# Cross-attention on eight cores: scores and query projection as plain fp32 products of one copy of each operand, instead of fp32r products of high and low parts

### Which function is being tuned?

```python
mu  = mean(x, axis=(1, 2));  var = var(x, axis=(1, 2))       # x, context: (64 samples, 64 channels, 256)
xn  = (x - mu) * rsqrt(var + 1e-5) * gamma[None, :, None] + beta[None, :, None]
q   = einsum('oc,ncs->nos', Wq, xn) + bq                     # 8 heads of 64 channels
k,v = split(einsum('od,nds->nos', Wkv, context) + bkv)
att = softmax(einsum('nhqc,nhkc->nhqk', q * 64**-0.25, k * 64**-0.25))
y   = einsum('nhqk,nhkc->nhqc', att, v)
out = x + einsum('co,nos->ncs', Wo, y) + bo                  # everything float32
```

### What was edited?

One copy of each operand is kept in fp32. A projection is one fp32 product over 64 rows (the half alternates with the pair of heads), and scores are one fp32 product for each query tile and head. The roundings on ScalarE and the differences on VectorE and GpSimd are gone; ScalarE's copy out of PSUM now frees the ring bank.

```diff
-        qk_high, qk_low = sb("qk_high", [P, H, CK], F32R), sb("qk_low", [P, H, CK], F32R)
-        x_parts = sb("x_parts", [P, B, S], F32R)
-
-
-
-        t_high, t_low = sb("t_high", [P, HP, B, S], F32R), sb("t_low", [P, HP, B, S], F32R)
-        ctx_high, ctx_low = sb("ctx_high", [P, B, K], F32R), sb("ctx_low", [P, B, K], F32R)
+        qk = sb("qk", [P, H, CK])
+
+
+
+        t = sb("t", [P, HP, B, S])
...
-                pe.wait_ge(x_low_ready, n + 1)
-                for part in (qk_high, qk_low):
-                    mm = pe.matmul(ring_bank(item)[:, :], part[:, 2 * hp:2 * hp + 2, :], x_parts[:, PAIR * n:PAIR * n + PAIR, :],
-                                   start=(part is qk_high), stop=(part is qk_low))
-                mm.then_inc(filled(item), 1)
+                pe.wait_ge(xhat_ready, PAIR * n + PAIR)
+                r = C * (hp % 2)
+                pe.matmul(ring_bank(item)[:, :], qk[r:r + C, 2 * hp:2 * hp + 2, :], xhat[r:r + C, PAIR * n:PAIR * n + PAIR, :],
+                          start=True, stop=True).then_inc(filled(item), 1)
...
             def scores(k):
                 s, hp = divmod(k, HP)
                 wait_copied(pe, ("t", s // PAIR, hp))
-                pe.wait_ge(ctx_low_ready, s // PAIR + 1)
+                if s < PAIR:
+                    pe.wait_ge(ctx_first_loaded, 16)
+                else:
+                    pe.wait_ge(ctx_rest_loaded, 16)
                 if k == 1:
                     pe.wait_ge(out_bias_ready, 1)
                 if k >= SCORE_SLOTS:
                     pe.wait_ge(exp_ready, k - SCORE_SLOTS + 1)
 
-                terms = ((t_high, ctx_high), (t_high, ctx_low), (t_low, ctx_high))
                 for qt in range(QT):
-                    for n, (t, keys) in enumerate(terms):
-                        for o in range(2):
-                            r = C * o
-                            mm = pe.matmul(score_banks[k % SCORE_SLOTS][:, o, K * qt:K * qt + K],
-                                           t[r:r + C, hp, s, P * qt:P * qt + P], keys[r:r + C, s, :],
-                                           start=(n == 0), stop=(n == len(terms) - 1))
+                    for o in range(2):
+                        r = C * o
+                        mm = pe.matmul(score_banks[k % SCORE_SLOTS][:, o, K * qt:K * qt + K],
+                                       t[r:r + C, hp, s, P * qt:P * qt + P], ctx_sb[r:r + C, s, :], start=True, stop=True)
                 mm.then_inc(scored, 1)
...
-            def round_query_key():
+            def copy_query_key():
                 wait_filled(act, ("qk",))
-                act.copy(qk_high[:, :, :].rearrange("r h c -> r (h c)"), ring_bank(("qk",))[:, :]).then_inc(qk_high_ready, 1)
+                act.copy(qk[:, :, :].rearrange("r h c -> r (h c)"), ring_bank(("qk",))[:, :]).then_inc(copied(("qk",)), 1)
...
-            def round_queries(item):
+            def copy_queries(item):
                 wait_filled(act, item)
                 n, hp = item[1:]
                 if n == 0 and hp == 0:
                     act.wait_ge(d_ready, 1)
-                act.activation(t_high[:, hp, PAIR * n:PAIR * n + PAIR, :], ring_bank(item)[:, :], ACT.Identity,
-                               bias=d_col[:, hp:hp + 1]).then_inc(t_high_ready, 1)
-
-            def round_context(n):
-
-                if n == 0:
-                    act.wait_ge(ctx_first_loaded, 16)
-                else:
-                    act.wait_ge(ctx_rest_loaded, 16)
-                act.copy(ctx_high[:, PAIR * n:PAIR * n + PAIR, :], ctx_sb[:, PAIR * n:PAIR * n + PAIR, :]
-                         ).then_inc(ctx_high_ready, 1)
...
-            def round_normal(n):
-
-                act.wait_ge(xhat_ready, PAIR * n + PAIR)
-                act.copy(x_parts[:, PAIR * n:PAIR * n + PAIR, :], xhat[:, PAIR * n:PAIR * n + PAIR, :]).then_inc(x_high_ready, 1)
...
-            round_context(0)
-            round_normal(0)
-            round_query_key()
+            copy_query_key()
             for hp in range(3):
-                round_queries(("t", 0, hp))
+                copy_queries(("t", 0, hp))
             exponentials(0)
-            round_queries(("t", 0, 3))
+            copy_queries(("t", 0, 3))
             copy_output_value()
             for i in range(STEPS + 3):
                 if i + 1 < STEPS:
                     exponentials(i + 1)
-                n, j = divmod(i, PAIR_STEPS)
-                if j == 1 and n + 1 < B // PAIR:
-                    round_context(n + 1)
-                if j == 2 and n + 1 < B // PAIR:
-                    round_normal(n + 1)
                 if i - 2 in SHARED_COPIES:
                     copy_turned(i - 2)
                 if 3 <= i:
                     copy_mix(i - 3)
                 for item in extras(i):
...
-            def low_normal(n):
-
-                samples = slice(PAIR * n, PAIR * n + PAIR)
-                dve.wait_ge(x_high_ready, n + 1)
-                dve.tensor_tensor(x_parts[C:P, samples, :], xhat[C:P, samples, :], x_parts[C:P, samples, :], ALU.subtract
-                                  ).then_inc(x_low_ready, 1)
-
-            def low_query_key():
-
-                dve.wait_ge(qk_high_ready, 1)
-                dve.tensor_tensor(qk_low[:, :, :].rearrange("r h c -> r (h c)"), ring_bank(("qk",))[:, :],
-                                  qk_high[:, :, :].rearrange("r h c -> r (h c)"), ALU.subtract).then_inc(copied(("qk",)), 1)
...
-            def low_queries(item):
-
-                n, hp = item[1:]
-                dve.wait_ge(t_high_ready, HP * n + hp + 1)
-                samples = slice(PAIR * n, PAIR * n + PAIR)
-                dve.scalar_tensor_tensor(out=t_low[:, hp, samples, :].rearrange("r s q -> r (s q)"), in0=ring_bank(item)[:, :],
-                                         scalar=d_col[:, hp:hp + 1],
-                                         in1=t_high[:, hp, samples, :].rearrange("r s q -> r (s q)"),
-                                         op0=ALU.add, op1=ALU.subtract).then_inc(copied(item), 1)
...
             normalise(0)
-            low_normal(0)
-            low_query_key()
             query_bias()
             dve.wait_ge(x_rest_loaded, 16)
             channel_moments(range(PAIR, PAIR + 3))
-            low_queries(("t", 0, 0))
             output_bias()
-            low_queries(("t", 0, 1))
             channel_moments(range(PAIR + 3, PAIR + 5))
             row_max(0)
-            low_queries(("t", 0, 2))
             row_max(1)
             reciprocal(0)
             channel_moments(range(PAIR + 5, B))
             join_moments(rest)
-            low_queries(("t", 0, 3))
...
-                if 1 <= i <= STEPS:
-                    for item in extras(i - 1):
-                        low_queries(item)
...
-                if i % PAIR_STEPS == 2 and i // PAIR_STEPS + 1 < B // PAIR:
-                    low_normal(i // PAIR_STEPS + 1)
...
-            def low_context(n):
-                samples = slice(PAIR * n, PAIR * n + PAIR)
-                pool.wait_ge(ctx_high_ready, n + 1)
-                pool.tensor_tensor(ctx_low[:, samples, :], ctx_sb[:, samples, :], ctx_high[:, samples, :], ALU.subtract
-                                   ).then_inc(ctx_low_ready, 1)
-
             pool.wait_ge(minus_half_ready, 1)
             inverse_root(*NORMS[0])
-            low_context(0)
             for k in range(STEPS - 1):
                 divide(k)
                 if k == 1:
                     inverse_root(*NORMS[1])
-                n, j = divmod(k, PAIR_STEPS)
-                if j == 1 and n + 1 < B // PAIR:
-                    low_context(n + 1)
```

More of the change, by code:

```diff
@@ L24 @@
 F32 = mybir.dt.float32
-F32R = mybir.dt.float32r
 ALU = mybir.AluOpType
@@ L165, in build @@
         beta_ready, x_centred_ready = sem("beta_ready"), sem("x_centred_ready")
-        xhat_ready, x_high_ready, x_low_ready = sem("xhat_ready"), sem("x_high_ready"), sem("x_low_ready")
-        qk_high_ready = sem("qk_high_ready")
+        xhat_ready = sem("xhat_ready")
         blocks_cleared, d_summed, d_ready = sem("blocks_cleared"), sem("d_summed"), sem("d_ready")
         out_bias_summed, out_bias_ready = sem("out_bias_summed"), sem("out_bias_ready")
-        t_high_ready, ctx_high_ready, ctx_low_ready = sem("t_high_ready"), sem("ctx_high_ready"), sem("ctx_low_ready")
         scored, max_ready, exp_ready = sem("scored"), sem("max_ready"), sem("exp_ready")
@@ L414, in round_queries @@
                     act.wait_ge(d_ready, 1)
-                act.activation(t_high[:, hp, PAIR * n:PAIR * n + PAIR, :], ring_bank(item)[:, :], ACT.Identity,
-                               bias=d_col[:, hp:hp + 1]).then_inc(t_high_ready, 1)
-            def round_context(n):
-                if n == 0:
-                    act.wait_ge(ctx_first_loaded, 16)
-                else:
-                    act.wait_ge(ctx_rest_loaded, 16)
-                act.copy(ctx_high[:, PAIR * n:PAIR * n + PAIR, :], ctx_sb[:, PAIR * n:PAIR * n + PAIR, :]
```

(5 more changed lines are left out.)

### What does the profiler show before the change?

How to read it: one execution, slowest core, us unless ns; L and a number is a source line. 1 busy time by engine, 2 the same in 40 slices (tenths; PEclk the granted TensorE clock), 3 DMA queues, 4 the chain that set the end, 5 groups by cost and what they waited for, 6 DMA issues and landing times.

```text
span 143.3 us, 3169 instructions; the slowest of 8 cores (138.5 to 143.3 us)
## 1 busy us (share of the span) xinstructions
PE 133.4 (93%) x1164; PEld 99.3 (69%) x1164; DVE 114.4 (80%) x205; ACT 88.0 (61%) x317; POOL 66.7 (47%) x45
## 2 busy tenths in 40 slices
PE   7488999995799999989999999899999999999993
PEld 7468987884566676667766767677667677776762
DVE  1265347798999889999988899999888889798820
ACT  1213123949567777595677776966777777577151
POOL 2050000567685555476655554765555567656000
PEclk9965555999999999999999999999999999999999
DMA  3999500000000000000000000000000000000000
GB/s 71 273 285 265 204 6 0 0 0 2 2 5 0 0 5 18 0 0 5 18 0 0 7 18 0 0 5 18 0 2 5 18 0 7 18 5 0 2 16 18
DMA packets 3006, 4.65 MB, mean 32 GB/s; under 512 B 944, under 2 KB 1968, under 8 KB 2992
## 3 DMA queue, kind: packets, MB, share of 16 engines
q1 hardware_dynamic: 2160, 3.68, 8.8%
q10 hardware_dynamic: 832, 0.79, 2.0%
HBM read 3.94 MB, written 0.52 MB: 31 GB/s over the span
## 4 chain that ended last, share of the span: by engine, by line
PE 66%; DVE 17%; DMA 6%; issue 5%; POOL 2%; ACT 1%; ACTq 1%
PE ring L316 17%; PE ring L330 16%; PE score_banks L299 14%; PE ring L281 8%; DMA wk_blocks<-wk 6%; DVE probs_t L582 5%; PE acc L344 4%; DVE xhat L523 4%; DVE neg_max L560 4%; PE score_banks L225 2%; PE ring L232 1%; POOL probs L668 1%; DVE t_low L548 1%; PE score_banks L259 1%; PE score_banks L239 1%
## 5 line engine op out<-in xcount | busy, mean ns | idle before, releaser
L668 POOL TENSOR_TENSOR probs<-probs,recip 128x1024 f32<-128x1024 f32 x31 | 58.7, 1894 | 56.3 <-DVE recip L566 56.3
L397 ACT ACTIVATE probs<-score_banks,neg_max 128x256 f32<-128x256 f32 x128 | 59.0, 481 | 8.7 <-DVE neg_max L560 8.7
L582 DVE COPY probs_t<-ring 128x512 f32<-128x512 f32 x62 | 39.5, 677 | 5.1 <-PE ring L316 5.1
L560 DVE TENSOR_REDUCE neg_max<-score_banks 128x4 f32<-128x1024 f32 x32 | 38.9, 1216 | 0.7 <-PE score_banks L299 0.5
L316 PE MATMUL ring<-ident,probs 128*128 128x128 f32 x256 | 35.5, 280 | 3.1 <-DVE probs_t L582 2.8
L316 PEld LDWEIGHTS ring<-ident,probs 128*128 128x128 f32 x256 | 27.3, 141 | 15.8 <-issue 13.5
L330 PE MATMUL ring<-probs_t,ctx_t_sb 128*64 128x256 f32 x256 | 34.2, 389 | 0.0
L397 ACT ACTIVATION_READ_ACCUMULATOR probs<-score_banks,neg_max 128x1 f32 x128 | 27.3, 214 | 0.0
L415 ACT ACTIVATE t_high<-ring,d_col 128x512 fp32r<-128x512 f32 x16 | 11.0, 690 | 19.2 <-PE ring L281 19.2
L299 PE MATMUL score_banks<-ctx_high,t_high 64*128 64x256 f32 x128 | 22.0, 341 | 0.3 <-ACT probs L397 0.3
L330 PEld LDWEIGHTS ring<-probs_t,ctx_t_sb 128*64 128x64 f32 x256 | 16.0, 136 | 8.2 <-issue 0.8
(11 more groups left out here) (53 smaller groups left out, 91.0 us busy)
## 6 DMA issues: line engine op xcount, KB each, us to landing
x_sb<-x SPq DMA_DIRECT2D x1, 768.0 KB, 9.4
ctx_sb<-ctx SPq DMA_DIRECT2D x1, 768.0 KB, 13.3
ctx_t_sb<-ctx_t SPq DMA_DIRECT2D x1, 512.0 KB, 13.9
x_res_sb<-x_res SPq DMA_DIRECT2D x1, 512.0 KB, 13.7
out<-y SPq DMA_DIRECT2D x8, 64.0 KB, 1.6
wvo_sb<-wvo ACTq DMA_DIRECT2D x1, 384.0 KB, 12.7
x_sb<-x SPq DMA_DIRECT2D x1, 256.0 KB, 5.2
wq<-wq ACTq DMA_DIRECT2D x1, 256.0 KB, 4.9
```

Of the source, the lines that this page charges most:

```text
L397: ins = act.activation(probs[:, k % PROB_SLOTS, o, qt, :], score_banks[k % SCORE_SLOTS][:, o, K * qt:K * qt + K], ACT.Exp, bias=neg_max[:, ...
L560: dve.tensor_reduce(neg_max[:, k, :], score_banks[k % SCORE_SLOTS][:, :, :].rearrange("r o (t k) -> r (o t) k", t=QT), AX.X, ALU.max, nega ...
L582: dve.tensor_copy(probs_t[:, k % TURNED_SLOTS, o, :, :].rearrange("r k q -> r (k q)"), ring_bank(item)[:, :]).then_inc(copied(item), 1)
L668: pool.tensor_tensor(rows, rows, recip[:, k, :].unsqueeze(2).broadcast_to([P, 2 * QT, K]), ALU.mult).then_inc(probs_ready, 1)
```

### What were the times without the change?

| | before |
|---|---|
| time, median of 3 runs | 146.9 us (146.84 to 147.4) |
| profiled execution, span of its slowest core | 143.3 us (cores 138.5 to 143.3) |
| TensorE products busy | 133.4 us (93%) |
| TensorE weight loads busy (overlap the products) | 99.3 us (69%) |
| VectorE busy | 114.4 us (80%) |
| ScalarE busy | 88.0 us (61%) |
| GpSimd busy | 66.7 us (47%) |
| chain that ended last, by engine | PE 66%, DVE 17%, DMA 6%, issue 5% |
| granted TensorE clock | 0.91 in 0 to 10 us, 0.50 in 10 to 20 us, 0.74 in 20 to 30 us, 1.00 after |

### Faster or slower?

The kernel now needs 4.6% more time.

| | before | after |
|---|---|---|
| time, median (lowest to highest) | 146.87 us (146.61 to 147.4, 4 runs) | 153.5 us (152.44 to 155.6, 4 runs) |
| ratio after to before, 95% interval | | 1.046 (1.030 to 1.062) |
| profiled execution, span of its slowest core | 143.3 us | 153.8 us |
| spans of the eight cores in it | 138.5 to 143.3 us | 144.2 to 153.8 us |
| TensorE products busy | 133.4 us (93%) | 144.0 us (94%) |

A forecast was written before the change was run, and what follows sets the result against it. TensorE was taken to bound the kernel from about 36 us on. Scores 3.6, projections 2.9, start 2, less 1.5 for VectorE's relief, made +7, so 153.9 us; likeliest 153.5, range 149 to 159 us.

The forecast's parts named there:

- TensorE bounds the steps: From about 36 us on TensorE limits the kernel, busy 19.51 of 20 us between 80 and 100 us.
- Scores: Each block of fp32 scores on TensorE takes about 1.04 us against 0.91; 0.13 x 28 = 3.6 us after the start.
- five slots: Four fp32 products, eight records, take five slots of about 0.21 us, as neighbouring halves overlap; read from the mix.
- Projection: Each fp32 projection on TensorE takes 0.86 to 0.93 us against 0.66; some 0.24 x 12 = 2.9 us.
- Relief of VectorE: Less VectorE work removes some TensorE waits later: minus 1.5 us.
- Start: Before the first row maximum, two projections and one block of scores at half clock add 1.7 us; 2 in all.
- The strongest way to the other side: VectorE, at 98%, truly limits and row halves overlap fully: about 144.5 us; chances faster 0.12, within 0.5% 0.06.
- no overlap of the halves: Far side: fp32 row halves of scores do not overlap, eight slots make 1.7 us a step, about 172 us.

### Why was the prediction right in its sum and where its steps were off?

The measured 153.5 us against 146.9 are 6.6 us of loss. Their main cause is the fp32 query projection: with it alone the kernel takes 154.0 us, ratio 1.052 (1.045 to 1.059), and with the fp32 scores alone 146.07 us, ratio 0.998 (0.993 to 1.003). About 4.2 us of the loss lie in the steps (113.3 us against 109.1 from the first transpose to the last product) and the rest in the start (from the first weight product to the first transpose).

- **TensorE bounds the steps.** Right after the change: it is busy all 20 us between 80 and 100, and the chain of waits stays on it there. Before, it was only half right: between 80 and 92 us the chain ran through VectorE, and the steps with a projection waited 0.16 us for a copy on ScalarE.
- **Scores: 1.04 us a block against 0.91.** Measured 1.06. The size was right, its reason was not: the prediction had neighbouring products on different halves overlap in five slots. With all products of one half ahead of all of the other the block still takes 1.07 us, so the halves run beside each other. As an estimate, two fp32 products of 256 columns on each half, four times 0.21 us, plus about 0.2 us at the ends make the block. The page "FP8 and Floating Point Precision" of the Trainium skill (TensorE Precision Notes) gives true fp32 four passes; the trace agrees, since a projection of 512 columns adds 0.86 us, and 4 x 512 columns at 2.4 GHz are 0.85 us. That tiles operate independently is what "TensorEngine Tiling (Array Packing)" of the Trainium skill (Key Properties) says, and the exchanged loops agree: 1.07 against 1.06 us.
- **Projection: 0.24 us more, twelve times.** This step failed: it priced the product alone. The product grew by 0.20 us (0.66 to 0.86); with the projection alone changed a step that holds one grew by 0.38 us (3.60 to 3.98). A loop closes over ScalarE: its copy of the mix result out of PSUM frees a bank of the ring, the projection must fill that bank (0.73 us before, 1.12 now), then ScalarE copies the projection, runs four exponentials and makes the next such copy, 3.98 us in all. TensorE's own products in such a step are 3.80 us; with the mix copy moved ahead of the last exponential the steps fell to 3.80 us, but the kernel did not get faster for it, since most of the gain came back as a wait for VectorE.
- **The same in the whole change.** With the scores already in fp32, the projection adds 0.39 us to a step (3.60 to 3.99): 0.20 for the product and 0.20 in the transposes ahead of it, which take 1.06 us in place of 0.86. Of that, 0.16 us is what TensorE takes to go from 128-row transposes to a 64-row product, which the prediction put at nothing. TensorE's own sum is 3.96 us there, so it nearly coincides with the loop; by these two sums shortening one alone would free little, which no run tried. That the prediction's 0.13 + 0.24 = 0.37 us for such a step is so near the measured 0.39 is luck.
- **Relief of VectorE: minus 1.5 us.** Too small. In the whole change the products of the steps grew by 6.7 us (28 blocks of scores by 0.157, 12 projections by 0.19) and the steps by 4.2, so 2.5 us came back, after the longer transposes are paid. With the fp32 scores alone all came back: their blocks add 4.4 us, and the steps still take 109.1 us. In the steps with a projection nothing is lost because TensorE had waited 0.16 us there; in the others waits for VectorE go (4.38 to 4.02 us once in eight steps).
- **Start: plus 2 us.** The mechanism, fp32 projections at half clock, was right, the size low. The prediction had a projection grow by about 0.6 us at half clock, which fits the third one of the kernel before (1.15 us, 22.41 to 23.56, against four doubled slots of 1.7); the first two, which stand between products over 128 rows and come ahead of the first scores, grew by 1.00 us each (1.00 to 2.00). The first scores grew by 0.29 (1.58 to 1.87), where 0.5 was put. The stretch from the first weight product to the first transpose grew from 20.5 to 24.1 us on the slowest core, and from 18.0 to 23.0 in the median; on cores at full clock it hardly grew (16.1 to 16.4 and 16.6). With the first four projections put back alone it is 20.7 us on the slowest core and the kernel takes 151.25 us. On six of eight cores the clock also came back late: after the first scores, at about 25 to 29 us, where in the kernel before 25 us was the latest; the prediction had left that out.
- **The strongest way to the other side**, VectorE as the true limiter, was real for the scores and repaid them; it could not repay the projection. Its 144.5 us also left out the 2 us that the prediction itself put on the start. That no overlap of the halves would give 172 us did not come about.

The sum came out because misses cancelled: 5.0 us for the steps (6.5 of products less 1.5 of relief) against 4.2 measured, and 2 us for the start against 2.4 (what is left of the 6.6) to 3.6 (the slowest cores of the two profiled executions). What stays open is whether the projection costs more for being fp32 or for standing on 64 rows, since no run changed one without the other.

### What carries over to other kernels?

Price an exchange of fp32r parts for one fp32 product by columns: a block of scores, three fp32r products on 64 rows against one fp32 product with both halves at work, cost TensorE little (0.91 to 1.06 us); a projection, two fp32r products over 128 rows against one fp32 product on 64, cost more (0.66 to 0.86 us) and lengthened what waits for it. Before pricing a product by engine time, follow its result: one that shares a ring of buffers with copies behind long work on another engine is paid in latency. Look also at what stands ahead of it, since a product on 64 rows behind 128-row transposes cost 0.16 us here. And change the two sides of such a switch one by one: here one side was free and the other was the whole loss.

### What did the runs show of the hardware that was not expected?

- **The half clock lasted longer in kernels with fp32 projections.** Two cores of the changed kernel, 4 and 5, in windows of 5 us (busy us of PE, PEld, DVE, ACT, POOL; then the granted clock, DMA share, GB/s), first core 4:

```profile
10.00:15.00 5.00, 5.00 (x32) 4.98 (x32) 1.89 (x8) 0.59 (x1) 0.71 (x1) 1.00 0.93 298
15.00:20.00 5.00, 5.00 (x28) 3.13 (x29) 1.20 (x5) 1.38 (x2) 0.00 (x0) 1.00 0.18 68
```

  and core 5:

```profile
15.00:20.00 5.00, 5.00 (x17) 3.27 (x16) 1.15 (x4) 0.61 (x1) 0.00 (x0) 0.50 0.20 81
20.00:25.00 5.00, 5.00 (x16) 3.17 (x17) 0.82 (x3) 0.76 (x2) 0.00 (x0) 0.50 0.00 0
25.00:30.00 5.00, 5.00 (x26) 3.10 (x24) 1.80 (x2) 1.96 (x8) 0.00 (x0) 0.61 0.01 3
```

  Core 5 was busy without a break from 11.9 us and still had 1.2 GHz until about 28 us; core 4, whose filler ran into the weight products without a gap, had 2.4 GHz from about 13 us by the pace of its products (the clock column gives 1.00 before that too). Core 6 had no such gap either and stayed at half clock until about 28 us, so the gap alone does not decide it. With more filler ahead of the weights the first projections ran at 2.4 GHz, and seven of eight cores then fell back to 1.2 GHz after fp32 projections over 64 rows and products of one column, with no break of more than 0.4 us in the work; cores 1 and 4 of the changed kernel ran the same products at full clock and did not fall back. In the kernel before, whose projections are fp32r over 128 rows, the core that kept the half clock longest had it until about 25 us, and so it was with the first four projections alone put back to that form. Why a given core falls on one side was not settled. "TensorE: Matmul & The Clock Gate" of the Trainium skill (What's actually happening) says that the throttled state is the default and activity releases it; core 4 agrees, but on core 5 work without a gap from 11.9 us had not released it by 25 us. The clock column itself can be off: core 3 is given 1.00 throughout, while its products of 20 to 29 us take twice their time (a projection 2.00 us).
- **Products on the other row half pass an earlier one.** With the fp32 projection alone, three fp32r score products that stand behind the projection in the program start at 77.19, 77.38 and 77.50 us, after the first of the projection's two records (77.09) and ahead of the second (77.62).
- **Going from the 128-row transposes to 64-row products costs about 0.16 us.** With fp32 scores alone the projection over 128 rows starts 0.86 us after the transposes began, the scores over 64 rows 1.02 us after them (82.81 to 83.83):

```profile
78.33 1.09 PE L315 MATMUL ring<-ident,probs 128*128 128x128 f32 x8
79.19 0.50 PE L280 MATMUL ring<-x_parts,qk_high 128*128 128x512 f32 x1
```

  "TensorEngine Tiling (Array Packing)" of the Trainium skill (Key Properties) says that changing the tiling mode drains TensorE; this trace agrees as far as the 0.16 us show it.
